# Embedding and feed-forward over flat groups of 512 tokens, and a cast moved from ScalarE to VectorE

### What does this kernel compute?

```python
def fake_quant(x):                                     # one scale for the whole tensor
    scale = max(abs(x)) / 127
    return clip(round(x / scale), -127, 127) * scale

h = patches @ W.T + b                                  # embedding, fp32
x = layernorm(h)
q, k, v = split(x @ fake_quant(w_in).T)                # each then fake_quant, per tensor
scores = fake_quant(q @ k.T / 4)
ctx = fake_quant(fake_quant(softmax(scores)) @ v)
y = ctx @ fake_quant(w_out).T
r = fake_quant(y) + fake_quant(x)
h = h + fake_quant((r - r.mean((0, 1))) / sqrt(r.var((0, 1)) + 1e-5))
t = layernorm(h)
out[:, 6:] = h[:, 6:] + gelu(t[:, 6:] @ W1 + b1) @ W2 + b2       # feed-forward, fp32
out[:, :6] = h[:, :6] + gated_pair_of_experts(t[:, :6])
```

### What does the change do?

The embedding and the feed-forward run over 49 groups of 512 tokens (four tiles of 128) without regard to images; scratch tensors are laid out flat to match. A product of high by (high and low) weights is one matmul of 384 columns, the product of low by high one of 192, and PSUM's two halves are added by VectorE. The second layer-norm transpose is a tile of 128 rows that holds the last 64 features twice, once as high part and once as low part. In the embedding ScalarE now makes the normalised values and copies the values out of PSUM; in the feed-forward it computes GELU twice, once into the high part and once into fp32, and rounds `r`.

The embedding:

```diff
+                def embed(g, q, t):
+                    par = q % 2
+                    if t == 0:
+                        pe.wait_ge(x_hi_ready, g + 1)
+                        pe.wait_ge(x_lo_ready, g + 1)
+                    if t >= 2 or later(g, 1):
+                        pe.wait_ge(h_ready, 4 * g + t - 1)
+                    toks = slice(t * 128, (t + 1) * 128)
+                    for k in range(KC):
+                        nc.tensor.matmul(ps_h[:, t % 2, 0:2 * D], x_hi[:, par, k, toks],
+                                         whl[:, k].rearrange("p a e -> p (a e)"), start=(k == 0), stop=False)
+                        mm = nc.tensor.matmul(ps_h[:, t % 2, D:2 * D], x_lo[:, par, k, toks], whl[:, k, 0, :],
+                                              start=False, stop=(k == KC - 1))
+                    mm.then_inc(embedded, 1)
...
+                def queries_keys(g, q):
+                    par = q % 2
+                    pe.wait_ge(t_split, g + 1)
+                    for s in range(3):
+                        if later(g, 1):
+                            pe.wait_ge(qk_copied, 3 * g + s - 2)
+                        for i, (m, part) in enumerate(((0, t1_hi), (0, t1_lo), (1, t2))):
+                            mm = nc.tensor.matmul(ps_qk[:, s, :], p.win[:, m, s * 128:(s + 1) * 128], part[:, par, :],
+                                                  start=(i == 0), stop=(i == 2))
+                        mm.then_inc(qk_ready, 1)
...
+                def body(g, q, left):
+                    following, after = (g + 1, (q + 1) % 4), (g + 2, (q + 2) % 4)
+                    queries_keys(g, q)
+                    values(g, q, 0)
+                    if left >= 2:
+                        embed(*after, 0)
+                    values(g, q, 1)
+                    if left >= 2:
+                        embed(*after, 1)
+                    if left >= 1:
+                        turn(*following)
+                    if left >= 2:
+                        embed(*after, 2)
+                        embed(*after, 3)
...
+                def normalise(g, q):
+
+                    par = q % 2
+                    act.wait_ge(pool_steps, 4 * g + 4)
+                    act.wait_ge(ln_turned, freed(g))
+                    if later(g, 2):
+                        act.wait_ge(x_searched, g - 1)
+                    for t in range(SUB):
+                        ins = nc.scalar.activation(ln[:, par, t, 0:D], h[:, par, t, :], ACT.Identity,
+                                                   bias=shift[:, par, t:t + 1], scale=rstd[:, par, t:t + 1])
+                    ins.then_inc(ln_made, 1)
+                    act.wait_ge(ln_made, g + 1)
+                    nc.scalar.copy(ln[:, par, :, D:256], ln[:, par, :, 128:D]).then_inc(ln_ready, 1)
...
+                    nc.scalar.activation(t2_top[:], ps_l[:, 1, :], ACT.Copy, scale=lower[:])
+                    nc.scalar.copy(lnT1[:, par, :], ps_l[:, 0, :])
+                    nc.scalar.copy(lnT2[:, par, :], ps_l[:, 1, :]).then_inc(lnT_ready, 1)
+
+                def copy_qk(g, q):
+                    par = q % 2
+                    act.wait_ge(qk_stored[par], landed(g, par))
+                    if later(g, 2):
+                        act.wait_ge(qk_searched, g - 1)
+                    for s in range(3):
+                        act.wait_ge(qk_ready, 3 * g + s + 1)
+                        nc.scalar.copy(qk[:, par, s, :], ps_qk[:, s, :]).then_inc(qk_copied, 1)
...
+                def add(g, q, t):
+                    par = q % 2
+                    if t == 0:
+                        dve.wait_ge(h_stored[par], landed(g, par))
+                        if later(g, 2):
+                            dve.wait_ge(ln_made, g - 1)
+                    dve.wait_ge(embedded, 4 * g + t + 9)
+                    nc.vector.tensor_tensor(h[:, par, t, :], ps_h[:, t % 2, D:2 * D], bias[:], ALU.add).then_inc(h_half, 1)
+                    dve.wait_ge(h_half, 4 * g + t + 1)
+                    nc.vector.tensor_tensor(h[:, par, t, :], ps_h[:, t % 2, 0:D], h[:, par, t, :],
+                                            ALU.add).then_inc(h_ready, 1)
+                    dve.wait_ge(h_ready, 4 * g + t + 1)
+                    nc.vector.bn_stats(stats[:, par, t, :], h[:, par, t, :]).then_inc(stats_ready, 1)
```

```diff
-                def integers(b, par):
+                def values(b, par):
                     act.wait_ge(scaled, done(b))
-                    act.wait_ge(qki_stored[par], landed(b, par))
                     act.wait_ge(vi_stored[par], landed(b, par))
-                    if not isinstance(b, int) or b >= 2:
-                        act.wait_ge(scores_ready, 3 * b - 1)
-                    nc.scalar.copy(qki[:, par, :], qk16[:, par, :])
                     nc.scalar.copy(vi[:, par, :].rearrange("p (n w) -> p n w", w=32)[:, :, 0:DH],
-                                   v16[:, par, :].rearrange("p (n w) -> p n w", w=DH)).then_inc(ints_ready, 1)
+                                   v16[:, par, :].rearrange("p (n w) -> p n w", w=DH)).then_inc(vi_ready, 1)
...
                         else:
                             for h in range(8, 12):
                                 head(ps, 2 * (h // 2 - J), par, h, range(128, 192), 64 * (h % 2))
+                            pe.wait_ge(tails_ready, done(b))
                             for i, g in enumerate((0, 1, 2, 0)):
                                 mm = nc.tensor.matmul(ps[32 * i:32 * i + 32, 2, 0:S], tails[:, par, g, :],
                                                       qki[:, par, (G + g) * S:(G + g + 1) * S], start=True, stop=True)
...
+                def integers(b, par):
+                    dve.wait_ge(scaled, done(b))
+                    dve.wait_ge(qki_stored[par], landed(b, par))
+                    if not isinstance(b, int) or b >= 2:
+                        dve.wait_ge(scores_ready, 3 * b - 1)
+                    nc.vector.tensor_copy(qki[:, par, :], qk16[:, par, :]).then_inc(ints_ready, 1)
+
+                integers(0, 0)
...
                         if k < 2:
                             nc.vector.tensor_reduce(peaks[:, k, bass.ds(b, 1)], ps[:, :, 0:2 * S], AX.XY,
                                                     ALU.max, apply_absolute_value=True).then_inc(scores_read, 1)
+                            if k == 1 and left:
+                                integers(b + 1, 1 - par)
                         else:
                             nc.vector.tensor_reduce(peaks[:, k, bass.ds(b, 1)],
                                                     ps[:, 0:3, 0:S], AX.XY, ALU.max, apply_absolute_value=True).then_inc(scores_read, 1)
```

The residual stage stores `r` flat, and GpSimd keeps the class tokens:

```diff
                     sp.wait_ge(r_ready, done(b))
-                    sp.dma_start(row(d["r"], b), r[:, par, :]).then_inc(r_stored[par], 16)
+                    sp.dma_start(d["r"].rearrange("p m (n s) -> n p m s", s=S)[bass.ds(b, 1)].rearrange("a p m s -> (a p) m s"), r[:, par, :].rearrange("p (m s) -> p m s", m=2)
+                                 ).then_inc(r_stored[par], 16)
...
+                def body(b, par, left):
+                    pool.wait_ge(r_ready, done(b))
+                    nc.gpsimd.tensor_copy(p.rcls[:, :, :, bass.ds(b, 1)].rearrange("p m i a -> p m (i a)"),
+                                          r[:, par, :].rearrange("p (m s) -> p m s", m=2)[:, :, 0:NCLS]
+                                          ).then_inc(cls_kept, 1)
...
                     dve.wait_ge(scaled, done(b))
                     dve.wait_ge(r_stored[par], landed(b, par))
                     dve.wait_ge(r_read, freed(b))
+                    dve.wait_ge(cls_kept, freed(b))
                     nc.vector.scalar_tensor_tensor(out=r[:, par, :], in0=y16[:, par, :],
                                                    scalar=p.col("y_unit", 1, E), in1=xq[:, par, :],
                                                    op0=ALU.mult, op1=ALU.add).then_inc(r_ready, 1)
```

The feed-forward (its weights are loaded and split in a block of their own ahead of it):

```diff
+                def up(g, q):
+                    par = q % 2
+                    pe.wait_ge(t_split, done(g))
+                    for f in range(FC):
+                        if f >= 3:
+                            pe.wait_ge(gelu_ready, FC * g + f - 2)
+                        elif not is_first(g):
+                            pe.wait_ge(gelu_ready, FC * g + f - 2)
+                        cols = slice(f * 128, (f + 1) * 128)
+                        parts = ((w1a_hi, t1_hi), (w1a_lo, t1_hi), (w1a_hi, t1_lo), (w1b_hi, t2), (w1b_lo, t2))
+                        for i, (ws, xs) in enumerate(parts):
+                            mm = nc.tensor.matmul(ps_u[:, f % 3, :], ws[:, cols], xs[:, par, :],
+                                                  start=(i == 0), stop=(i == 4))
                         mm.then_inc(hidden_ready, 1)
...
+                def down(g, q):
+                    par = q % 2
+                    pe.wait_ge(gT_split, FC * g + FC)
+                    for t in range(SUB):
```

(123 more changed lines are left out.)

892 lines of the change are left out of this document (471 added, 421 removed).

### What does the profiler show before the change?

How to read it: one execution, slowest core, us unless ns; L and a number is a source line. 1 busy time by engine, 2 the same in 40 slices (tenths; PEclk the granted TensorE clock), 3 DMA queues, 4 the chain that set the end, 5 groups by cost and what they waited for, 6 DMA issues and landing times. The chain is left out here.

```text
span 5637.4 us, 129701 instructions
## 1 busy us (share of the span) xinstructions
PE 3242.2 (58%) x35528; PEld 2716.1 (48%) x35528; DVE 4669.0 (83%) x8202; ACT 3970.5 (70%) x10319; POOL 1691.3 (30%) x3223
## 2 busy tenths in 40 slices
PE   7999983333211111111115888887620299999998
PEld 7999971111100000000004666665420299999998
DVE  6888878888899999999998999997469766666663
ACT  3444436767799999999997999997667455555553
POOL 6777751111000000000004666664000133333331
PEclk9999985555555555555555555555555599999999
DMA  6777767777422222222223444444877511111111
GB/s 182 220 222 221 222 182 183 183 181 183 114 67 65 65 68 65 67 65 65 68 63 93 130 131 133 132 130 150 238 217 208 158 54 54 54 53 53 54 54 33
DMA packets 432209, 687.78 MB, mean 122 GB/s; under 512 B 50764, under 2 KB 324112, under 8 KB 431952
## 3 DMA queue, kind: packets, MB, share of 16 engines
q1 hardware_dynamic: 413744, 610.30, 37.4%
q10 hardware_dynamic: 18432, 77.08, 5.3%
HBM read 377.10 MB, written 310.08 MB: 122 GB/s over the span
## 5 line engine op out<-in xcount | busy, mean ns | idle before, releaser
L775 ACT ACTIVATE ex<-n_out,sc 98x196 f32<-98x196 uint8 x3072 | 1361.1, 444 | 101.5 <-DVE n_out L813 101.4
L512 PE MATMUL ps_s<-qki_in 16*98 16x196 bf16 x3072 | 217.9, 380 | 1262.5 <-DVE n_out L813 1254.1
L512 PEld LDWEIGHTS ps_s<-qki_in 16*98 16x98 bf16 x3072 | 94.6, 173 | 1385.8 <-DVE n_out L813 1369.8
L813 DVE SCALAR_TENSOR_TENSOR n_out<-ps_s,sc,max 98x1568 uint8<-98x1568 f32 x384 | 710.8, 1851 | 13.7
L957 PE MATMUL ps_at<-identb,at 98*98 98x98 bf16 x6144 | 602.5, 286 | 174.9 <-DVE at L869 122.4
L957 PEld LDWEIGHTS ps_at<-identb,at 98*98 98x98 bf16 x6144 | 540.6, 198 | 313.7 <-DVE at L869 264.1
L801 DVE TENSOR_REDUCE rowmax<-ps_s 98x8 f32<-98x1568 f32 x384 | 683.5, 1780 | 3.6 <-PE ps_s L512 3.6
L1536 ACT ACTIVATE gT<-ps_u,b 128x196 f32<-128x196 f32 x768 | 283.3, 420 | 533.4 <-PE ps_u L1472 533.4
L911 ACT ACTIVATE c_ex<-n_in,sc 98x1568 f32<-98x1568 uint8 x384 | 601.4, 1603 | 33.6 <-DMA n_in<-scratch_n 30.9
L869 DVE TENSOR_SCALAR at<-c_ex,rowsum 98x196 bf16<-98x196 f32 x1920 | 600.7, 375 | 5.5 <-ACT c_ex L911 5.5
L775 ACT ACTIVATION_READ_ACCUMULATOR ex<-n_out,sc (+1 forms) x3072 | 571.5, 186 | 0.0
(11 more groups left out here) (199 smaller groups left out, 10590.2 us busy)
## 6 DMA issues: line engine op xcount, KB each, us to landing
xp<-in_x ACTq DMA_DIRECT2D x128, 588.0 KB, 4.3
scratch_n<-n_out SPq DMA_DIRECT2D x128, 450.2 KB
n_in<-scratch_n SPq DMA_DIRECT2D x128, 450.2 KB
scratch_qk<-qk SPq DMA_DIRECT2D x128, 294.0 KB, 5.1
qkf<-scratch_qk SPq DMA_DIRECT2D x512, 73.5 KB, 3.0
scratch_qki<-qki_out SPq DMA_DIRECT2D x128, 294.0 KB, 2.5
qki_in<-scratch_qki SPq DMA_DIRECT2D x128, 294.0 KB, 2.8
scratch_ctx<-cx SPq DMA_DIRECT2D x128, 294.0 KB, 2.9
```

The source lines that it names most:

```text
L512: mm = nc.tensor.matmul(ps[:, 2 * j + c, 0:S], qki[32 * j:32 * j + DH, g * S + c * P:g * S + (c + 1) * P], qki[32 * j:32 * j + DH, (G + g) ...
L775: ins = nc.scalar.activation(ex[:, (par + g) % 2, k * S:(k + 1) * S], n[:, par, g, k * S:(k + 1) * S], ACT.Exp, scale=p.col("neg_s_unit", ...
L813: nc.vector.scalar_tensor_tensor(out=n[:, par, g, :].rearrange("p (n s) -> p n s", s=S), in0=ps_s[:, slot, :, 0:S], scalar=p.col("neg_s_f" ...
```

### What were the times without the change?

| what | value |
|---|---|
| time, median of 3 | 5650.01 us |
| time of the profiled execution | 5639.16 us |
| its span (first to last instruction) | 5637.4 us |
| mean granted TensorE clock | 0.671 |
| VectorE busy over the span | 4669.0 us, 83% |
| ScalarE busy | 3970.5 us, 70% |
| TensorE matmul busy | 3242.2 us, 58% |
| GpSimd busy | 1691.3 us, 30% |
| HBM read, written | 377.10 MB, 310.08 MB |

### What was predicted before the run?

Bounds: TensorE plus handoffs in the feed-forward, mainly DMA in the embedding, VectorE in scores. 5650 - 180 (embedding) - 280 (feed-forward) + 45 (scores 15, small terms 30) = 5235, taken as 5215 us for better overlap; range 5060 to 5370.

### What happened to the run time?

Change in run time: -5.3%.

The changed kernel takes 5349.72 us, the median of 3 runs (5349.13 to 5351.68), against 5650.01: a ratio of 0.9473, 95% interval 0.9451 to 0.9494. Its profiled execution took 5349.13 us, its span is 5347.3 us.

The account below looks back on a forecast made before the run.

Parts of the forecast that it names:

- The feed-forward: Feed-forward stage: TensorE asks 14.5 to 16 us a group; with handoffs 16.2 us, 795 us in all, 280 us gained.
- the pair: Matmuls of 384 and 192 columns, 24 a group in each product: about 0.16 to 0.19 plus 0.11 us.
- The embedding: Embedding stage: 12.3 us a group of 512 tokens, 600 us in all against 782 before, 180 us gained.
- Two of the terms: Embedding, per group: ScalarE at about 10 us by its copies, DMA 12 us at full share.
- The feared clock: Embedding and feed-forward: waiting TensorE drops to clock 0.50, 20 to 25 us a group, about 5850 us; slower 0.06.
- The cast: Scores stage: the cast costs VectorE 0.67 us an image; with the moved wait for tails, 15 us lost.
- the later wait for the tails: Scores: VectorE's idle time before its reductions, 0.79 us an image, mostly goes as this wait moves.
- Small terms: The experts' longer front, their late weights and the weight block: together 30 us added.
- a better overlap: Whole kernel: overlap a little better likelier than worse, so the sum of 5235 was lowered to 5215 us.

### Why was the prediction right in direction and range, and where it failed?

**The feed-forward was priced rightly, and it is the main cause of the gain.** The prediction took 16.2 us for a group of 512 tokens, from 0.21 to 0.25 us for a matmul of 512 columns and 0.27 to 0.30 for a pair of 384 and 192; the trace has 0.233, 0.285 and 16.03 us. (Inside the pair two errors met: 0.16 to 0.19 and 0.11 were forecast, 0.20 and 0.09 came.) The stage fell from 1109.5 to 817.1 us, and these 292 us are the main cause of the measured 300. It was bound by TensorE before (95% busy at clock 1.00) and after (98%). An image took 36 up matmuls of 0.1125 us and 36 down matmuls of 0.09, 37.2 ns a token; a group takes 30 of 0.233 and 24 pairs of 0.285, 27.0 ns a token. The difference times 25,088 tokens is 255 us. The other 37 us were not taken apart; fewer handoffs are a guess.

**What made TensorE's work smaller: fewer columns, and matmuls long enough to hide their weights.** With the up product cut back into matmuls of 192 and 128 columns, columns and products unchanged, the kernel took 5468.9 us instead of 5349.7, and each matmul 0.11 us whatever its length. So in a run of short matmuls with 128-column weights one takes 0.11 us at the least, which 196 columns did not fill and 512 do; that was worth 107 us of the stage by the pace of its groups. It goes with the weights and is not a fixed cost of a matmul: with 98-column weights the 192 columns of the down product took 0.09 us before the change, and with 128-column weights, cut into matmuls of 192 again, 0.34 us for three. The Trainium skill's page TensorE: Matmul & The Clock Gate (section on LDWEIGHTS) gives the load of weights in ns as their columns divided by 1.2, an estimate of 107 ns for 128 columns; the trace is near it, with 0.11 to 0.1125 us. Cutting the down product's 384 columns back into two cost 15 us of stage time. A sixth product of zero weights in each up part, as many products as before the change, cost 28 us, not the 69 of its matmuls, because 0.8 us a group fell into waits that TensorE had: TensorE set most of the pace, not all.

**The embedding was the step that failed.** It was priced at 12.3 us a group, the largest of what TensorE, the DMA and ScalarE each need by themselves, with nothing for the waits between them: 180 us gained. It took 16.15 us, no better than the 15.96 us that 512 tokens took before, and the stage ended 17 us later. Two of the terms were fair or high: ScalarE was busy 9.6 us a group (about 10 forecast), the DMA 10.0 (0.62 of the time at 218 GB/s; 12 forecast). TensorE, with 10.5 to 11.4 forecast, was busy 12.6, part of it at half clock. But none of the three was the limit, for each was idle for a fifth of the group or more. The limit was a circle: ScalarE copies the transposed layer norm, VectorE splits it into high and low parts, TensorE makes queries and keys, ScalarE copies those, and only then goes on to what the next group needs. ScalarE stood idle some 5 us of each 16.3 at this one place.

**Part of that circle was a collision that was not priced.** The split's two subtractions should take 0.7 us each and took 1.05 and 2.82, because both operands lay in SBUF while GpSimd was in the middle of subtractions of its own, for the low part of the patches (2.4 to 2.8 us each). With the first operand read from PSUM they took 0.69 and 0.68 us and the kernel 5239.0 us (ratio 0.9295 against 0.9473); with GpSimd's subtraction nearly left out and the operands in SBUF they took 0.69 and 0.69, and the kernel 5198.1 in a single run. The two runs change different things and meet in the same 0.69. The Trainium skill's page SBUF — State Buffer (section Who interferes with whom) has it as a lock held for a whole instruction, between a VectorE operation with two SBUF inputs and a GpSimd operation that reads SBUF; the trace agrees: each of the two ends 0.54 us after the end of the GpSimd operation that was under way. The collision cost some 1.9 us a group, 91 us in all by the pace of the groups; the kernel's time fell by 100 us by the ratios.

**The rest of the miss is only described, not tested.** Without the collision a group takes 14.3 us, 2 more than forecast. ScalarE's time in it is 9.6 us of work, 2.7 of waiting for the products of queries and keys and 1.6 of waiting for the layer norm's shift, which GpSimd makes after the low part of the patches. With that low part nearly left out the second wait was 0.5 us and a group took 13.6. No run shortened the first wait by itself.

**The feared clock came in part.** The way to a slower kernel was that TensorE falls to clock 0.50 in both stages. In the feed-forward it stayed at 1.00. In the embedding the mean was 0.90: soon after some 3.4 us without a matmul the products for queries and keys ran at 0.50, 0.43 us apart instead of 0.23. With the split reading PSUM it was 0.97, and with GpSimd's subtraction nearly left out 0.94, so the fall did not go away with the collision, and how much of the time went through the clock no run shows. The price put on this way was also too low for its own terms: 20 to 25 us a group in both stages, 49 groups each, give about 5800 to 6290 us, not 5850.

**In scores the sign was wrong.** The cast was to cost VectorE 0.67 us an image and lose 15 us; it took 456 ns, and the stage gained 34 us. (The row it was taken from, 259 ns for 392 columns, gives 0.78 us by proportion for the 1176 columns of the cast; the 0.67 does not follow from it.) With the cast back on ScalarE alone the stage ran at 4.71 us an image against 4.67 with it on VectorE and 4.92 before, so the cast's place is worth almost nothing, and the gain is that of the other edits. The likeliest of them is the later wait for the tails, for which TensorE had waited 127.6 us in 500 before and, by the rows, not at all after; that edit was not tried by itself.

**Small terms and the sum.** The experts and the weights of the feed-forward were to add 30 us; the experts added 10, and the weights are inside the 292. Softmax to residual came out 8.5 us longer, nearly all of it in the context stage, whose loop is the same: VectorE's scaling there took 380 ns on average where it took 375, 1920 times; why stays open. The forecast of 5215 was 135 us too low. The embedding gave 197 us less than forecast, scores 49 and the feed-forward 12 more, and the small terms were 11 smaller, which leaves 125. Another 20 had been taken off for a better overlap that did not come, and some 10 go the other way because the profiled execution of the kernel before was 11 us below its median. That the result still fell inside the range, 20 us from its slow end, owes something to luck: without the 49 us from scores, where a loss had been priced, it would have lain outside.

### What carries over to other kernels?

When every engine of a stage is well below full, adding up each engine's work gives only a lower bound: draw the circle of handoffs of one period from the timeline and add up what stands in it. In that circle, keep VectorE from reading two SBUF operands while GpSimd reads SBUF; an operand that is still in PSUM cost nothing more here (0.69 us from either side, undisturbed) and took 100 to 111 us off this kernel. And stream long through TensorE's weights: in a run of short matmuls with 128 columns of weights each, one of 192 or 196 columns cost the same 0.11 us here as one of 128.

### What did the runs show of the hardware that was not expected?

In a run of short fp32r matmuls with 128-column weights, those of 128 columns and those of 192 start equally far apart (0.11 us); with 98-column weights 192 columns took 0.09, and so did 192 columns behind a matmul of 384 with 128-column weights. VectorE's cast of 1176 int16 values to bf16 took 456 ns, where the 259 ns for 392 values would give 777 by proportion. Read as a fixed part and a part by length, the two rows give about 160 ns fixed and 0.25 ns a column, an estimate from these two sizes alone. GpSimd's subtraction, too, lost by the collision: 2672 ns on average beside the form of the split that reads only SBUF, 2381 beside the form that reads PSUM.
